# Masked attentions: the next scores ahead of the last quad's turn, which VectorE copies; last attention: division ahead of the head scaling

## The diff under test

In the masked attentions the masks of quads 0 to 2 open their banks (`start=True`) one iteration earlier, each behind a turn of the iteration before; the scores close them. Quad 3 keeps the order of scores, then mask. The new semaphore `qk_used` tells that the scores have read `qT` and `k4`. TensorE does the next scores before it turns the last quad, and the projections of query and values follow that turn. VectorE copies the last quad between the first and second maximum, in place of ScalarE, and ScalarE copies the query ahead of all four exponentials. In the last attention VectorE divides before it scales the heads.

```diff
+                def hide_keys(k, r, opens):
+                    if opens:
+                        pe.wait_ge(exp_done[r], n0 + k)
+                    pe.wait_ge(hideb_ready, n0 - B + k + 1)
+                    return nc.tensor.matmul(pbank[r], hider[:], hideb[:].unsqueeze(1).broadcast_to([128, QH, S]),
+                                            start=opens, stop=not opens)
                 def hidden_scores(k):
...
+                    pe.wait_ge(exp_done[QUADS - 1], n0 + k)
                     for r in range(QUADS):
-                        pe.wait_ge(exp_done[r], n0 + k)
-                    for r in range(QUADS):
+                        last = r == QUADS - 1
...
-                        nc.tensor.matmul(pbank[r], qT[q, :], k4[...], start=True, stop=False)
-                    pe.wait_ge(hideb_ready, n0 - B + k + 1)
-                    for r in range(QUADS):
-                        nc.tensor.matmul(pbank[r], hider[:], hideb[...], start=False, stop=True).then_inc(s_mm[r], 1)
+                        nc.tensor.matmul(pbank[r], qT[q, :], k4[...],
+                                         start=last, stop=not last).then_inc(qk_used if last else s_mm[r], 1)
+                    hide_keys(k, QUADS - 1, False).then_inc(s_mm[QUADS - 1], 1)
...
                     def body(k, left=5, first=False):       # TensorE, masked
                         if left > 1:
                             hidden_scores(k + 1)
                         if not first:
+                            turn(k, 3)
+                        if left > 2:
+                            project_qv(k + 2)
+                        if not first:
                             pe.wait_ge(k4_ready, ...)
-                            pe.wait_ge(xT_copied, ...)
                             outputs(k)
                             denominators(k)
-                        if left > 1:
-                            turn(k + 1, 0)
-                        if left > 2:
-                            project_qv(k + 2)
-                        if left > 1:
-                            turn(k + 1, 1)
-                        if first:
-                            pe.wait_ge(xT_copied, n0 + 2)
-                        else:
+                        for r in range(2):
+                            if left > 1:
+                                turn(k + 1, r)
+                            if left > 2:
+                                hide_keys(k + 2, r, True)
+                        if not first:
                             project7(k)
...
                             turn(k + 1, 2)
-                            turn(k + 1, 3)
+                        if left > 2:
+                            hide_keys(k + 2, 2, True)
...
                 def leave_query(k):                         # ScalarE; the same in leave_keys of VectorE
-                    act.wait_ge(s_mm[QUADS - 1], n0 + k)
+                    act.wait_ge(qk_used, n0 - B + k)
...
                     def body(k, left=3):                    # ScalarE, masked
-                        if left > 1:
-                            for r in range(QUADS - 1):
-                                exponentiate(k + 1, r)
                         if left > 2:
                             leave_query(k + 2)
                         if left > 1:
-                            exponentiate(k + 1, QUADS - 1)
+                            for r in range(QUADS):
+                                exponentiate(k + 1, r)
                             copy_turned(k + 1, 2)
                         if left > 2:
                             leave_values(k + 2)
-                        if left > 1:
-                            copy_turned(k + 1, 3)
...
                         if left > 1:                        # VectorE, masked
-                            for r in range(QUADS):
+                            maximum(k + 1, 0)
+                        if not first:
+                            copy_turned(k, 3)
+                        if left > 1:
+                            for r in range(1, QUADS):
                                 maximum(k + 1, r)
...
+                        if not first:                       # VectorE, last attention
+                            divide(k)
                         if left > 2:
                             scale_heads(k + 2)
-                        if not first:
-                            divide(k)
```

More of the change, by code:

```diff
@@ L234, in bass_decoder_stack @@
         hideb_ready = sem("hideb_ready")
+        qk_used = sem("qk_used")
         tab_mm = sem("tab_mm")
@@ L667, in hidden_scores @@
                     pe.wait_ge(k4_ready, n0 + k + 1)
+                    pe.wait_ge(exp_done[QUADS - 1], n0 + k)
                     for r in range(QUADS):
-                        pe.wait_ge(exp_done[r], n0 + k)
-                    for r in range(QUADS):
+                        last = r == QUADS - 1
                         q = slice(32 * r, 32 * r + 32)
-                        nc.tensor.matmul(pbank[r], qT[q, :], k4[q, :, :].rearrange("p j s -> p (j s)"), start=True, stop=False)
-                    pe.wait_ge(hideb_ready, n0 - B + k + 1)
-                    for r in range(QUADS):
-                        nc.tensor.matmul(pbank[r], hider[:], hideb[:].unsqueeze(1).broadcast_to([128, QH, S]),
-                                         start=False, stop=True).then_inc(s_mm[r], 1)
+                        nc.tensor.matmul(pbank[r], qT[q, :], k4[q, :, :].rearrange("p j s -> p (j s)"),
+                                         start=last, stop=not last).then_inc(qk_used if last else s_mm[r], 1)
+                    hide_keys(k, QUADS - 1, False).then_inc(s_mm[QUADS - 1], 1)
                 def turn_tokens7(k):
@@ L705, in attention @@
                     turn_tokens7(1)
+                    for r in range(QUADS - 1):
+                        hide_keys(0, r, True)
                     def body(k, left=5, first=False):
@@ L711, in body @@
                         if not first:
+                            turn(k, 3)
+                        if left > 2:
+                            project_qv(k + 2)
+                        if not first:
                             pe.wait_ge(k4_ready, n0 + min(k + 2, B) if isinstance(k, int) else n0 + k + 2)
-                            pe.wait_ge(xT_copied, n0 + min(k + 3, B) if isinstance(k, int) else n0 + k + 3)
                             outputs(k)
                             denominators(k)
-                        if left > 1:
-                            turn(k + 1, 0)
-                        if left > 2:
-                            project_qv(k + 2)
-                        if left > 1:
-                            turn(k + 1, 1)
-                        if first:
-                            pe.wait_ge(xT_copied, n0 + 2)
-                        else:
+                        for r in range(2):
[4 more added lines that the diff above has]
+                        if not first:
                             project7(k)
@@ L1419, in leave_keys @@
                     dve.wait_ge(qkv_mm, n0 + k + 1)
-                    dve.wait_ge(s_mm[QUADS - 1], n0 + k)
+                    dve.wait_ge(qk_used, n0 - B + k)
                     V.scalar_tensor_tensor(k4, under(p_k7, QH), cols[:, 2 * l + 1:2 * l + 2], over(smask[:, l, :], S),
```

## The computation

```python
# layers 1 and 2 (masked): per batch element, 16 heads of 8
q = heads(layernorm(x) @ Wq + bq); k = heads(ctx @ Wk + bk); v = heads(ctx @ Wv + bv)
s = where(mask, q @ k.T * scale, very_negative)
x = x + merge(softmax(s) @ v) @ Wo + bo
...
# layer 3: no mask, but q and k are normalised within each head
q = layernorm(heads(layernorm(x) @ Wq), g, b) * sqrt(8); k = layernorm(heads(ctx @ Wk), g, b)
x = x + merge(softmax(q @ k.T) @ v) @ Wp + bp
```

## The kernel as it stood

| | before |
|---|---|
| median of three runs | 3034.64 us |
| profiled execution, its time | 3034.4 us |
| its span in the trace | 3032.3 us |
| mean granted TensorE clock | 0.92 |
| PE matmul busy | 2532.5 us (84%) |
| DVE busy | 2112.1 us (70%) |
| ACT busy | 1605.4 us (53%) |
| POOL busy | 351.5 us (12%) |
| one iteration of a masked attention | 7.74 us (two attentions of 32) |
| one iteration of the last attention | 9.05 us (one of 32) |
| VectorE: two copies of turned quads | 1.28 us |
| VectorE: reciprocal and product of the division | 0.96 and 0.29 us |
| GpSimd: end of the roots to start of the head scaling | 0.18 us |

### Its profile

How to read it: one execution, slowest core, us unless ns; L and a number is a source line. 1 busy time by engine, 2 the same in 40 slices (tenths; PEclk the granted TensorE clock), 3 DMA queues, 4 the chain that set the end, 5 groups by cost and what they waited for, 6 DMA issues and landing times. The chain is left out here.

```text
span 3032.3 us, 67869 instructions
## 1 busy us (share of the span) xinstructions
PE 2532.5 (84%) x22988; PEld 1946.9 (64%) x22988; DVE 2112.1 (70%) x3999; ACT 1605.4 (53%) x4063; POOL 351.5 (12%) x812
## 2 busy tenths in 40 slices
PE   2788878787878748997999997999857777799998
PEld 1555656565556545665999995666425556699997
DVE  4999999999999867887111115888778887533333
ACT  2566666666666416775344433777117775344443
POOL 0000000000000001112000000111015554000000
PEclk9898989898888869997999998999779998899999
DMA  2000000000000000000000000000000000000001
GB/s 86 2 3 2 3 2 3 2 3 2 3 2 2 1 0 9 9 9 17 8 14 7 14 0 5 9 8 8 0 6 14 16 14 14 4 10 10 10 10 31
DMA packets 41609, 28.04 MB, mean 9 GB/s; under 512 B 8528, under 2 KB 37712, under 8 KB 41424
## 3 DMA queue, kind: packets, MB, share of 16 engines
q1 hardware_dynamic: 41552, 27.29, 3.1%
HBM read 25.18 MB, written 2.10 MB: 9 GB/s over the span
## 5 line engine op out<-in xcount | busy, mean ns | idle before, releaser
L1074 ACT ACTIVATE attention_space<-pb,nmax 128x128 f32<-128x128 f32 x2048 | 570.7, 413 | 187.5 <-DVE nmax L1408 127.0
L1742 DVE SCALAR_TENSOR_TENSOR X<-pb,expert_space,X 128x128 f32<-128x128 f32 x768 | 216.2, 344 | 586.3 <-PE pb L940 585.7
L1249 ACT ACTIVATE expert_space<-pb,expert_space 128x512 f32<-128x512 f32 x512 | 323.8, 687 | 469.9 <-PE pb L929 443.1
L634 PE MATMUL pb<-cst,attention_space 128*128 128x128 f32 x2048 | 372.6, 312 | 170.8 <-ACT attention_space L1074 166.6
L940 PEld LDWEIGHTS pb<-expert_space 128*128 128x128 f32 x4096 | 484.6, 192 | 32.9 <-DVE X L1742 18.6
L940 PE MATMUL pb<-expert_space 128*128 128x128 f32 x4096 | 486.2, 276 | 18.9 <-ACT expert_space L1249 18.9
L1353 DVE COPY_PREDICATED attention_space<-attention_space 128x1552 f32<-128x1552 uint8 (+2 forms) x192 | 447.8, 2332 | 7.5 <-DVE attention_space L1344 1.7
L634 PEld LDWEIGHTS pb<-cst,attention_space 128*128 128x128 f32 x2048 | 251.1, 156 | 258.9 <-ACT attention_space L1074 234.3
L929 PE MATMUL pb<-XTs,w1s 128*128 128x512 f32 x1536 | 396.7, 403 | 1.0 <-POOL w1s L488 1.0
L929 PEld LDWEIGHTS pb<-XTs,w1s 128*128 128x128 f32 x1536 | 278.4, 190 | 52.8 <-issue 1.9
L1408 DVE TENSOR_REDUCE nmax<-pb 128x4 f32<-128x512 f32 x384 | 238.5, 684 | 73.1 <-PE pb L675 68.1
(11 more groups left out here) (223 smaller groups left out, 3764.9 us busy)
## 6 DMA issues: line engine op xcount, KB each, us to landing
ctxb<-ctx_t SPq DMA_DIRECT2D x128, 64.0 KB, 1.7
expert_space<-f_w SPq DMA_DIRECT2D x16, 256.0 KB, 2.8
expert_space<-f_w SPq DMA_DIRECT2D x32, 128.0 KB, 2.1
ctxv<-ctx_t SPq DMA_DIRECT2D x32, 64.0 KB, 1.7
out<-X SPq DMA_DIRECT2D x1, 2048.0 KB, 8.7
wat<-attn_w SPq DMA_DIRECT2D x1, 1024.0 KB
attention_space<-iota_in SPq DMA_DIRECT2D x1, 516.0 KB
wf<-f_w SPq DMA_DIRECT2D x1, 512.0 KB
```

The lines of the kernel that those rows point to most:

```text
L634: t = nc.tensor.transpose(pbank[4 + r % 2][:, j * S:(j + 1) * S], prob[:, QH * r + j, :], ident)
L1074: e = nc.scalar.activation(prob[:, h, :], src, ACT.Exp, bias=nmax[:, h:h + 1])
L1249: nc.scalar.activation(hT[g % 2][:, c, :], pbank[(g * nch + c) % H_BANKS][:, :], ACT.Gelu, bias=b1b[p][:, c:c + 1]).then_inc(e_gelu, 1)
L1742: a = V.scalar_tensor_tensor(X[:, b, :], pbank[4 + g % Y_BANKS][:, t * D:(t + 1) * D], WGT[:, bass.ds(2 * pair + (b * n + p), 1)], X[:, b, ...
```

## A guess before measuring

The prediction took a loop through three engines (exponentials, last turn, next scores, first mask, first maximum) to bound the masked attentions at 7.74 us an iteration. It summed 3034.6 + 17 (masked) + 4 (last attention) = 3055 us, between 3022 and 3070.

## Measured

The edit cost 1.8% of the run time.

The changed kernel takes 3091.93 us (median of four runs, 3088.15 to 3092.33) against 3033.61 us before: ratio 1.0185, 95% interval 1.0172 to 1.0199, slower by 58 us. The forecast was 3055 us, between 3022 and 3070.

What follows compares the result with a forecast made beforehand.

Steps and rivals of the forecast that it cites:

- the loop of exponentials, turn, scores, mask and first maximum: Masked attentions, kernel before: three engines' chain sets the 7.74 us iteration, VectorE idle 1.00 us; the change cuts it.
- the loop from the keys through scores, turn, copy and denominators: Masked attentions, changed kernel: the chain that is left, about 8.0 us an iteration, VectorE waiting for turn and denominators.
- VectorE's work: Masked attentions: a third copy of about 0.6 us raises VectorE's busy time from some 6.6 to 7.2 us an iteration.
- The length of the loop: Masked attentions: copy ends 2.75 us after the keys, reciprocal at 4.9, then 3.14 to the keys' end: about 8.0 us.
- outputs and denominators follow: Masked attentions, behind the last quad's copy ending at 2.75 us: the reciprocal starts 2.11 us behind the outputs' start, at 4.9.
- The 2.1 us ahead of the copy: Masked attentions, keys' end to copy's start: scores and one mask 1.50 us, turn 0.66 us, with the handover 2.1 us.
- The number of times: Masked attentions: 0.27 us more in each of some 62 iterations, +17 us.
- The first maximum: Masked attentions: VectorE's first maximum need not wait for all masks; no size of its own was given.
- The last attention: Division fills the 1.05 us wait for GpSimd's roots but delays heads, second turn and copy: +0.15 us in 31 iterations, +4 us.
- The other side: VectorE hardly waits: 0.34 us less 62 times, 0.2 less in the last attention, about 3007 us; chance of faster 0.19.
- the 0.2 us of loop overhead: Masked attentions, faster case: added to VectorE's 7.2 us of work to set the iteration, 0.34 us less 62 times.

Runs made afterwards that it cites:

- the swap alone: The kernel before with only the last attention changed, VectorE dividing ahead of the head scaling: 3037.63 us, ratio 1.0015.

## Looking back

### Why the forecast had the direction and the loop, but a third of the size

The main cause of the 58 us is a loop through TensorE and VectorE in the masked attentions: the change put the last quad's turn behind the next scores and its copy behind the first maximum, so that keys, scores, turn, copy, outputs, denominators, division and keys wait for one another in turn, 8.46 us in each iteration against 7.74 before. It is shown: with that turn put back ahead of the scores, and the copy moved ahead of the first maximum, the same work took 3015 us instead of 3092, and an iteration 7.27 us.

**What bounded the kernel before, and which loop is left.** The prediction named the loop of exponentials, turn, scores, mask and first maximum, said that the change cuts it, and that the loop from the keys through scores, turn, copy and denominators takes its place, with VectorE waiting for the turn and for the denominators. The new loop is shown by the runs. The waits came out in part: VectorE waits 0.18 us for the turn and 0.57 us for the denominators in the changed kernel, but also 0.44 us for the scores, ahead of the first maximum, which was not named. That the old loop alone set the 7.74 us was not tested by itself.

**VectorE's work.** The prediction put it at 7.2 us in an iteration with the third copy, and held that the waits, not this load, set the time. Right: with the loop broken an iteration took 7.27 us and VectorE was busy for 98% of it, 7.1 us. VectorE's load is not what the change cost: its idle time in an iteration stayed at 1.2 us from before to after, which looks like a load, but the same three copies fit into 7.27 us. With the copy given to ScalarE, VectorE relieved, the kernel still took 3088 us.

**The length of the loop.** Here the step failed: 8.0 us were summed, 8.45 measured, so 0.27 us more in an iteration became 0.71.

| part of the loop | forecast | measured |
|---|---|---|
| keys' end to the copy's start (scores, one mask, turn) | 2.1 us | 2.26 us |
| the copy | 0.65 us | 0.69 us |
| copy's end to outputs' start | 0 | 0.35 us |
| outputs to reciprocal | 2.11 us | 2.02 us |
| reciprocal to the keys' end | 3.14 us | 3.13 us |
| sum | 8.0 us | 8.45 us |

The durations read from the rows of before held to 0.1 us. What was mis-sized are the handovers from VectorE to TensorE (from one's end to the other's start), above all "outputs and denominators follow", which counted no time at all between the copy's end and the outputs' start. TensorE needed 0.35 us there and 0.24 us between the keys and the scores, because waits that had long been fulfilled stood behind the one that ends last. With that wait made the last of the list, both became 0.12 us, the iteration 8.16 us and the kernel 3068 us. The 2.1 us ahead of the copy were a slip besides: their two terms, 1.50 us for scores and mask and 0.66 us for the turn, make 2.16 us without any handover. The rows of the kernel before already put 0.23 us ahead of the scores and 0.42 us ahead of the outputs down to "issue", time in which TensorE waited for nothing that the profile shows; whether that is the same cost was not tested.

**The number of times.** The prediction multiplied by 62 iterations and left out the start. From the first to the second keys of each masked attention the changed kernel takes 12.4 and 11.8 us, before 8.4 us: 7.3 us of the 49.8 us that the two attentions lost, the steps behind them the other 42.5. With the turn and the copy moved ahead the first interval is just as long (12.4 and 11.6 us), so this part is not the loop's. The timeline of ScalarE in the first pass shows some of it, before (two lines) and in the changed kernel:

```profile
1143.16 1.28 ACT L1074 ACT_TABLE_LOAD   x1
...
1147.91 3.20 ACT L1074 ACTIVATE attention_space<-pb,nmax 128x128 f32<-128x128 f32 x12 [3.47 <-DVE nmax L1408]
...
1147.61 0.37 ACT L1030 ACTIVATE qTs<-pb,cols 128x128 f32<-128x128 f32 x1 [6.09 <-PE pb L697]
1148.00 1.28 ACT L1083 ACT_TABLE_LOAD   x1
1149.29 4.25 ACT L1083 ACTIVATE attention_space<-pb,nmax 128x128 f32<-128x128 f32 x16
```

The load of the exponential's table (1.28 us) now stands behind the copied query and ahead of the first exponential. In the kernel before it ran from 1143.16, ahead of the first maximum, in idle time. The first exponential starts 3.0 us after the start of the first maximum (1146.29) where it was 0.7 us (from 1147.19). That this is the greater part of the 7.3 us was not tested.

**The first maximum.** The prediction said that it need not wait for all masks. It gained little from that, 0.35 us: the scores' start to the first maximum went from 1.50 us to 1.15. The four quads' scores end close together: eight passes of 0.64 us each (the median) run in 1.14 us, and the first maximum starts as the last of them ends. The Trainium skill, "TensorE: Matmul & The Clock Gate", section "Why this matters for your kernels", says that matmuls with a small contraction in distinct row groups run concurrently; the trace agrees, with 1.14 us for eight.

**The last attention.** The prediction said that the division would fill the wait for the roots but hold up the scaled heads and the second turn, 0.15 us in an iteration, 4 us in all. Right in kind, and in size within the noise: the swap alone costs 1.8 to 7.3 us, the steps went from 9.05 to 9.15 us, 0.10 us of the 0.15, and the second copy waits 0.75 us for its turn.

**The other side.** The way to a faster kernel, that turn and denominators come early enough for VectorE hardly to wait, did not occur in this order of work. The same condition, made true by turning and copying ahead of the scores and the first maximum, gave 3015 us, near the 3007 us put on it. That nearness is partly luck: an iteration took 7.27 us where 7.4 were summed (the 0.2 us of loop overhead in that sum had no row; 98% busy leaves 0.16 us), the longer start took 7 us back, and the last attention lost 3 us where 6 were to be gained.

### What to carry to other kernels

When a change breaks one loop, write down the loop that takes its place as a chain of starts, with every handover as a term of its own: here the durations were right within 0.1 us, and two handovers of 0.24 and 0.35 us, for which next to nothing was counted, more than doubled the loss in each iteration. An engine that is given work in its idle time gains nothing if that work waits for something later than the old idle time did: here the third copy paid only when its input came early and it ran ahead of the first maximum. Where an instruction waits for several semaphores, put the one that comes last at the end of the list: on TensorE this alone took the changed kernel from 3092 to 3068 us.

### What the runs showed of the hardware

The order of TensorE's waits had a price in this kernel. With one fulfilled wait behind the late one the scores started 0.24 us after the keys, with two the outputs started 0.35 us after the copy; with none both started after 0.12 us. The Trainium skill, "Perfetto Trace Analysis", section "Identifying Dependency Chains", says that an instruction that waits on several engines may have further wait instructions inserted ahead of it. The profile's rows show no such instructions; what the runs show is that the order of the waits changed the start, by 0.12 and 0.23 us.
